# A graph attention layer: ring of 20 row tiles, a new order of the prologue, and the add of copied accumulators after weight 4

## The edit

The ring has 20 slots; the four last of them are the buffer of x (`xs`), reused once every tile of x is normalised, so x's last eight tiles are loaded again into `xm` for the end. x comes in six chunks instead of five and its statistics in other units. Two groups are normalised by GpSimd alone. The wide transposes (`c_wide`) and that of the minimum (`low`) stand at other places of TensorE's order. The row sum of y moves from VectorE to ScalarE, and the first bit test stands ahead of the mean's copy. The first super tile ends with two weight tiles in quarters instead of one. In super tiles 2 and 3 the add of the copied accumulators stands after weight 4 instead of after weight 2. Two loops over super tiles are written out. The branch for unusual inputs (not taken here) loads x anew.

```diff
@@ -36,16 +36,17 @@
     T = N // P
     GT = 4
     G = T // GT
-    CHUNK = (1, 1, 2, 2, 2)
+    CHUNK = (4, 4, 4, 4, 8, 8)
     C = len(CHUNK)
-    UNITS = ((0, 1), (1, 2), (2, 4), (4, 6), (6, 7), (7, 8))
+    UNITS = ((0, 1), (1, 2), (2, 3), (3, 4), (4, 6), (6, 8))
     ST = 8
     S = T // ST
     SC = ST * P
...
     HB = ST // 2
     QB = ST // 4
-    R = 16
+    R = 20
+    RX = 4
     WR = 8
     XN = 4
     D = F + 1
@@ -63,15 +64,15 @@
     FP16_TOP = 65000.0
     GB = 2
     GB0 = 4
-    LOW_AT = 3
+    LOW_AT = 4
     LAST = 4
-    LAST0 = 1
+    LAST0 = 2
     WARM = 30
-    WARM_TURN = (6, 14, 10)
+    WARM_TURN = (6, 14, 4)
 
     AHEAD = 8
 
-    COPY_AT, ELU_AT, ADD_AT, OUT_AT = 1, (9, 11, 13, 15), (2, 1, 2, 2), 20
+    COPY_AT, ELU_AT, ADD_AT, OUT_AT = 1, (9, 11, 13, 15), (2, 1, 4, 4), 20
...
@@ -121,7 +123,7 @@
         vf = sb("vf", [P, T])
         cp = sb("cp", [P, N])
         gs = sb("gs", [P, T, 2 * D], fp16)
-        ring = sb("ring", [P, R, SC], i32)
+        ring = sb("ring", [P, R - RX, SC], i32)
         junk = sb("junk", [P, 2, 2, SC], bf16)
         bits = sb("bits", [P, S * T // 2])
         w = sb("w", [P, WR, SC])
@@ -132,6 +134,14 @@
         rt = sb("rt", [P, ST])
         res = sb("res", [P, ST, F])
         en = sb("en", [P, ST, F])
+
+        late_slots = xs[:, :, :].rearrange("p (k t) f -> p k (t f)", k=RX).bitcast(i32)
+
+        def slots(n, k):
+
+            if n % R < R - RX:
+                return ring[:, n % R:n % R + k, :]
+            return late_slots[:, n % R - (R - RX):n % R - (R - RX) + k, :]
...
@@ -266,7 +279,7 @@
         def _(sp):
             at = 0
             for c in range(C):
-                b = slice(at * GT, (at + CHUNK[c]) * GT)
+                b = slice(at, at + CHUNK[c])
                 sp.dma_start(xs[:, b, :], x_v[:, b, :]).then_inc(x_in[c], 16)
                 at += CHUNK[c]
 
@@ -275,7 +288,11 @@
 
                     sp.wait_ge(w_ready, n - R + 1)
                     sp.wait_ge(bits_ready, (n - R) // 2 + 1)
-                sp.dma_start(ring[:, n % R, :], adjT[n]).then_inc(adj_in[n % R], 16)
+                if n == R - RX:
+
+                    sp.wait_ge(xn_pool, G)
+                    sp.wait_ge(xn_dve, len([g for g in range(G) if DVE_TILES[g]]))
+                sp.dma_start(slots(n, 1), adjT[n].unsqueeze(1)).then_inc(adj_in[n % R], 16)
             for half in range(2):
 
...
@@ -325,6 +343,7 @@
             pool.dma_start(cp[:, SC:N], scratch[:, :].rearrange("t q -> (t q)").partition_broadcast(P)).then_inc(c_in, 16)
 
             pool.dma_start(out_v[:, 0:(S - 1) * ST, :], x_v[:, 0:(S - 1) * ST, :]).then_inc(x_out, 16)
+            pool.dma_start(xm[:, :, :], x_v[:, (S - 1) * ST:T, :]).then_inc(x_late, 16)
             pool.wait_ge(x_out, 16)
             for s in range(S - 1):
 
...
@@ -390,6 +409,16 @@
             for g in range(G):
                 if g + 1 < G:
                     turn(g + 1)
+                if g == 3:
+
+                    pe.wait_ge(cq_ready, 1)
+                    c_wide(0)
+                    c_wide(1)
+                if g == LOW_AT:
+
+                    pe.wait_ge(low_ready, 1)
+                    pe.wait_ge(c_dve, 1)
+                    nc.tensor.transpose(ps[:, 7, 0:P], low[:, :].to_broadcast([P, P]), ident[:, :]).then_inc(low_turned, 1)
 
                 pe.wait_ge(yT_ready, g + 1)
 
@@ -401,17 +430,6 @@
                 last.then_inc(h_mm, 1)
                 if g == 1:
                     keep_warm(WARM_TURN[2])
-                if g == 2:
-
-                    pe.wait_ge(cq_ready, 1)
-                    c_wide(0)
-                    c_wide(1)
-                if g == LOW_AT:
-
-                    pe.wait_ge(low_ready, 1)
-                    pe.wait_ge(c_dve, 1)
-                    nc.tensor.transpose(ps[:, 7, 0:P], low[:, :].to_broadcast([P, P]),
-                                        ident[:, :]).then_inc(low_turned, 1)
 
             def products(s, first, jb, banks, ends=False):
                 if banks[0] == 0:
...
@@ -548,14 +566,14 @@
 
             def test_bits(s, pair, first):
 
-                for k in (2 * pair, 2 * pair + 1):
-                    act.wait_ge(adj_in[k % R], 16 * (s * (T // R) + (k // R + 1)))
+                n = s * T + 2 * pair
+                for k in (n, n + 1):
+                    act.wait_ge(adj_in[k % R], 16 * (k // R + 1))
                 if not (first and pair < 2):
 
                     act.wait_ge(bits_ready, s * (T // 2) + (pair - 1))
-                k = 2 * pair % R
-                nc.scalar.activation(junk[:, pair % 2, :, :], ring[:, k:k + 2, :], ACT.Square, bias=-0.5,
-                                     accum_out=bits[:, bass.ds(s * (T // 2) + pair, 1)]).then_inc(bits_ready, 1)
+                nc.scalar.activation(junk[:, pair % 2, :, :], slots(n, 2), ACT.Square, bias=-0.5,
+                                     accum_out=bits[:, s * (T // 2) + pair:s * (T // 2) + pair + 1]).then_inc(bits_ready, 1)
 
             deviations(0)
             deviations(1)
@@ -564,14 +582,14 @@
             rectify(1)
             read_h(0)
             deviations(3)
+            rectify(2)
+            deviations(4)
             read_h(1)
             act.wait_ge(h_act, 2)
             factors(slice(0, ST))
-            rectify(2)
-            deviations(4)
             rectify(3)
+            deviations(5)
             read_h(2)
-            deviations(5)
             rectify(4)
             act.wait_ge(c_turned, 1)
             nc.scalar.copy(cp[:, 0:SH], ps[:, 6, :]).then_inc(c_act, 1)
@@ -586,18 +604,24 @@
             act.wait_ge(consts_ready, 1)
             g_high(0)
             rectify(7)
+            read_h(5)
             g_high(1)
-            read_h(5)
             g_high(2)
             read_h(6)
             g_high(3)
+
+            act.wait_ge(yT_ready, G)
+            nc.scalar.activation(ysum_in[:, :], ysum[:, 0:G], ACT.Identity, accum_out=ysum[:, G:G + 1]).then_inc(ysum_sum, 1)
             read_h(7)
+            act.wait_ge(ysum_sum, 1)
+            nc.scalar.copy(square[:, :], ysum[:, G:G + 1].to_broadcast([P, P])).then_inc(ysum_ready, 1)
             act.wait_ge(h_act, G)
             factors(slice(ST, T))
             nc.scalar.activation(vf[:, RUN_GROUPS * GT:T], hs[:, RUN_GROUPS * GT:T, NS2], ACT.Exp, bias=bias_v[:, :],
                                  scale=-1.0).then_inc(v_ready, 1)
             g_high(4)
             g_high(5)
+            test_bits(0, 0, True)
 
             act.wait_ge(mean_mm, 1)
             nc.scalar.mul(mean_rows[:, 0:F], ps[:, 4, 0:F], MEAN).then_inc(mean_hi, 1)
@@ -636,7 +660,7 @@
 
             def rounds(s, first):
                 for jb in range(T):
-                    if jb % 2 == 1:
+                    if jb % 2 == 1 and not (first and jb == 1):
                         test_bits(s, jb // 2, first)
                     if first and jb + AHEAD < T:
                         g_high(jb + AHEAD)
@@ -646,13 +670,14 @@
                         elu_part(s - 1, ELU_AT.index(jb))
 
             rounds(0, True)
-            with act.Fori(1, S) as s:
+            for s in range(1, S):
                 rounds(s, False)
 
             act.wait_ge(w_in, 32)
             act.wait_ge(mean_mm, 1)
             nc.scalar.activation(square[:, :], wT_sb[:, :], ACT.Square, accum_out=norm2[:, :]).then_inc(norm_ready, 1)
-            nc.scalar.activation(xm[:, :, :], xs[:, (S - 1) * ST:T, :], ACT.Identity, bias=-1.0).then_inc(xm_ready, 1)
+            act.wait_ge(x_late, 16)
+            nc.scalar.activation(xm[:, :, :], xm[:, :, :], ACT.Identity, bias=-1.0).then_inc(xm_ready, 1)
             act.wait_ge(acc_free, S)
             act.wait_ge(out_done, 16 * (S - 1))
...
@@ -694,10 +719,10 @@
             first_of = [sum(CHUNK[:c]) for c in range(C)]
 
             def moments(g):
-                if g in first_of:
-
-                    dve.wait_ge(x_in[first_of.index(g)], 16)
                 for t in range(g * GT, (g + 1) * GT):
+                    if t in first_of:
+
+                        dve.wait_ge(x_in[first_of.index(t)], 16)
                     nc.vector.bn_stats(bst[:, t, :], xs[:, t, :]).then_inc(stats_step, 1)
 
             def aggregate(u):
...
@@ -748,25 +772,23 @@
             nc.vector.tensor_scalar(ww[:, NS2:NS2 + 1], ps[:, 7, 1:2], -1.0, None, ALU.mult).then_inc(ww_ready, 1)
             shifts(1)
             normalise(1)
+            aggregate(2)
             moments(3)
-            aggregate(2)
-            moments(4)
             shifts(2)
             normalise(2)
+            aggregate(3)
+            moments(4)
+            shifts(3)
+            normalise(3)
             moments(5)
-            normalise(3)
-            aggregate(3)
+            aggregate(4)
             moments(6)
-            shifts(3)
-            normalise(4)
-            aggregate(4)
+            shifts(4)
+            moments(7)
+            aggregate(5)
             split(1, slice(0, ST))
-            moments(7)
```

(33 more changed lines are left out.)

## The computation

```python
h = jnp.maximum(_layernorm(x, axis=-1), 0.0)
def _L0_gnn_ref(x, adj, W, a):          # x is h here
    h = x @ W
    s1 = h @ a[:128, 0]; s2 = h @ a[128:, 0]
    e = jax.nn.leaky_relu(s1[:, None] + s2[None, :], negative_slope=0.2)
    scores = jnp.where(adj > 0, e, -9e15)
    attention = jax.nn.softmax(scores, axis=1)
    return jax.nn.elu(attention @ h)
out = x + _L0_gnn_ref(h, adj, W, a)
```

## Where the time went without the edit

| what | value |
|---|---|
| time, median of 3 runs | 208.32 us (208.19 to 208.41) |
| the profiled execution | 208.61 us, of which the span is 206.9 us |
| TensorE (PE) busy | 195.0 us, 94% of the span |
| VectorE (DVE) busy | 191.8 us, 93% |
| ScalarE (ACT) busy | 169.5 us, 82% |
| moved by DMA | 74.83 MB, mean 362 GB/s |
| weights, line 808 | 124 instructions, 1275 ns each |
| first weight starts | 19.84 us |
| TensorE's first product of weights | 25.15 us |

### One profiled run, no edit

The page is one execution under the profiler, slowest core; times in us unless marked ns, Lnnn a source line. Parts: engine busy times, 40 slices in busy tenths (PEclk is TensorE's granted clock), DMA queues, the critical chain, the costliest instruction groups (busy, mean ns, idle before and its releaser), DMA issues.

```text
span 206.9 us, 5892 instructions
## 1 busy us (share of the span) xinstructions
PE 195.0 (94%) x2251; PEld 179.0 (86%) x2251; DVE 191.8 (93%) x301; ACT 169.5 (82%) x273; POOL 18.7 (9%) x42
## 2 busy tenths in 40 slices
PE   6879899999999799999999999999999999999990
PEld 6769789999889699999999899999998999999980
DVE  1889999999999999999999799999996999999974
ACT  2367979999999889999565899999465999996652
POOL 1585012000000000001000000010000000010033
PEclk9999999999999999999999999999999999999997
DMA  6999977999999999999999999999999999997002
GB/s 149 370 418 418 419 291 253 389 392 399 415 420 412 420 416 422 416 418 416 329 401 419 417 420 420 420 420 373 360 418 419 420 421 420 420 418 195 1 0 103
DMA packets 20642, 74.83 MB, mean 362 GB/s; under 512 B 2436, under 2 KB 2704, under 8 KB 20368
## 3 DMA queue, kind: packets, MB, share of 16 engines
q1 hardware_dynamic: 19440, 69.74, 83.8%
q0 software_dynamic: 752, 4.73, 7.8%
q10 hardware_dynamic: 432, 0.13, 0.3%
HBM read 72.48 MB, written 3.68 MB: 368 GB/s over the span
## 4 chain that ended last, share of the span: by engine, by line
PE 66%; DVE 12%; DMA 9%; ACT 6%; issue 3%; POOL 2%; SPq 0%; DVEq 0%; POOLq 0%
PE ps L434 40%; PE ps L437 21%; DMA ring<-in_adjT 6%; DVE w L808 6%; PE ps L399 3%; ACT junk L557 3%; DMA xs<-in_x 3%; DVE gs L815 2%; POOL w L317 1%; ACT gs L547 1%; PE ps L362 1%; DVE acc L848 1%; ACT w L530 1%; PE ps L436 1%; DVE res L898 1%
## 5 line engine op out<-in xcount | busy, mean ns | idle before, releaser
L434 PE MATMUL ps<-gs,w 128*128 128x258 f16 x1024 | 173.7, 273 | 1.6 <-DVE acc L848 1.1
L437 PE MATMUL ps<-gs,w 128*128 128x129 f16 x1024 | 172.9, 220 | 0.0
L808 DVE SCALAR_TENSOR_TENSOR w<-cp,cqp,ring 128x1024 f32<-128x1024 f32 (+1 forms) x124 | 151.5, 1275 | 0.7 <-PE ps L437 0.5
L557 ACT ACTIVATE junk<-ring 128x2048 bf16<-128x2048 int32 x64 | 121.5, 1899 | 11.3 <-issue 10.0
L434 PEld LDWEIGHTS ps<-gs,w 128*128 128x128 f16 x1024 | 99.9, 98 | 15.7 <-DVE w L808 1.3
L437 PEld LDWEIGHTS ps<-gs,w 128*128 128x128 f16 x1024 | 100.0, 98 | 0.5
L332 POOL DMA_DIRECT2D out<-en x3 | 2.6, 879 | 147.4 <-DVEq L866 147.4
L557 ACT ACTIVATION_READ_ACCUMULATOR junk<-ring (+1 forms) x64 | 12.0, 187 | 0.0
L701 DVE BATCH_NORM_STATS2 bst<-xs 128x6 f32<-128x128 f32 x32 | 6.9, 277 | 4.7 <-DMA xs<-in_x 4.7
L547 ACT ACTIVATE gs<-hs,vf 128x129 f16<-128x129 f32 x32 | 11.2, 392 | 0.0
L815 DVE SCALAR_TENSOR_TENSOR gs<-hs,vf,gs 128x129 f16<-128x129 f32 x32 | 10.9, 344 | 0.0
(11 more groups left out here) (81 smaller groups left out, 73.3 us busy)
## 6 DMA issues: line engine op xcount, KB each, us to landing
ring<-in_adjT SPq DMA_DIRECT2D x128, 512.0 KB, 14.8
xs<-in_x SPq DMA_DIRECT2D x3, 512.0 KB, 6.4
cp<-c_scratch POOLq DMA_DIRECT2D x1, 1536.0 KB, 9.4
out<-in_x POOLq DMA_DIRECT2D x1, 1536.0 KB, 14.5
out<-en POOLq DMA_DIRECT2D x3, 512.0 KB, 8.5
xs<-in_x SPq DMA_DIRECT2D x2, 256.0 KB, 3.8
out<-res SPq DMA_DIRECT2D x2, 256.0 KB, 2.0
wT_sb<-in_wT ACTq DMA_DIRECT2D x1, 64.0 KB, 4.5
```

Of the source, the lines that this page charges most:

```text
L434: nc.tensor.matmul(ps[:, i, 0:2 * D], hi, gs[:, jb, :], start=(jb == 0), stop=False)
L437: last = nc.tensor.matmul(ps[:, i, 0:D], lo, gs[:, jb, 0:D], start=False, stop=(jb == T - 1))
L557: nc.scalar.activation(junk[:, pair % 2, :, :], ring[:, k:k + 2, :], ACT.Square, bias=-0.5, accum_out=bits[:, bass.ds(s * (T // 2) + pair, ...
L808: nc.vector.scalar_tensor_tensor(w[:, jb % WR, :], cp[:, bass.ds(s * SC, SC)], cqp[:, jb, 1:2], ring[:, jb % R, :], ALU.max, ALU.mult).the ...
```

## On the chip

Slower: a run takes 1.3% more time than it did.

The changed kernel takes 211.08 us, median of 6 runs (210.76 to 211.75); the kernel before takes 208.39 us (208.19 to 208.50, 6 runs). The ratio is 1.0133, 95% interval 1.0116 to 1.0151: 2.7 us slower. The forecast of 209.9 us had the direction, and the time lies 0.18 us above its range. The profiled execution took 210.80 us, near the fastest of the six, with a span of 209.1 us against 206.9 us; so the traces account for 2.2 us of the 2.7.

The account below looks back on a forecast made before the run. VectorE was taken to bound the first super tile, TensorE the rest from about 71 us. Sum: 208.3 - 0.35 - 0.1 + 0.2 + 2.1, less 0.2 for loop steps, gave 209.9 us, range 208.2 to 210.9.

Parts of the forecast that it names:

- the removed work: VectorE's path before the first boundary: row sum and its copy, 0.15 and 0.23 us, removed, about 0.35 us gained.
- an earlier first weight: Prologue: two normalised tiles move to GpSimd, wide transposes wait one more TensorE turn; first weight 0.1 us earlier, ±0.5.
- loop steps: Four dropped loop steps, counted as 0.2 us less in the sum.
- the early bit test: On ScalarE ahead of the mean's copy; may hold VectorE back by 0.2 us.
- VectorE sets the pace up to the first boundary, TensorE after it: VectorE limits the first super tile; from about 71 us TensorE never starves and ends near 201 us.
- At the boundary into super tile 2 two weights of 1.2 us stand in the way: 1.3 us lost: First add would end at 115.7 us, while TensorE is done at 114.45 us and needs it: 1.3 us lost.
- At the next boundary weight 4 waits for the buffer of weight 28 (there are eight buffers), free 1.0 us before TensorE's end: 0.9 us lost: Boundary into super tile 3: after that buffer frees, a 1.2 us weight and 0.65 us add leave 0.9 us lost.
- The term of 2.1 us for both boundaries: Boundaries into super tiles 2 and 3, add after weight 4: together 2.2 us, less about 0.1 for existing waits.
- The transfers bring nothing, as VectorE had no idle time behind their gap: The ring of 20 fills a gap in the transfers, but VectorE had no idle time behind it there.

## Looking back

### Why the forecast had the direction and missed the size

The main cause of the 2.7 us is the place of one add. In super tiles 2 and 3 VectorE added the low half to the copied accumulators after weight 4 instead of after weight 2, and TensorE, which may not begin the next super tile before that add, stood idle 1.37 and 1.13 us at the two boundaries. With the add put back after weight 2 and all else as changed the kernel took 208.91 us beside 208.67 us for the kernel before (ratio 1.0012, against 1.0133 with the whole change); with the add alone moved in the kernel before it took 210.76 us, a ratio of 1.0114.

The forecast of 209.9 us was 1.2 us short. It had this mechanism, with 2.1 us for it; by the ratios of the two runs just named it cost 2.4 to 2.5 us. The larger miss is the rest of the change: my terms for it add up to a gain of 0.45 us (0.35 for the removed work, 0.1 for an earlier first weight, 0.2 for loop steps, less 0.2 for the early bit test), and the runs showed no gain, 0.25 us of loss at a ratio of 1.0012 (1.0001 to 1.0024), and nothing at a ratio of 0.9997 (0.9983 to 1.0012) with 224 unused bytes that bring the transfers back to their old rate. What is left of the 1.2 us is a start from 208.3 instead of 208.39 us, and rounding.

Point by point:

- *VectorE sets the pace up to the first boundary, TensorE after it.* Held. In every trace with the add after weight 2 TensorE took 129.9 us from there to its last product.
- *At the boundary into super tile 2 two weights of 1.2 us stand in the way: 1.3 us lost.* Held: 1.33 us between TensorE's end and its resumption.
- *At the next boundary weight 4 waits for the buffer of weight 28 (there are eight buffers), free 1.0 us before TensorE's end: 0.9 us lost.* Held in kind: VectorE waited 1.89 us for TensorE there, began weight 4 0.93 us before TensorE's end, and 1.09 us were lost. The run with the add after weight 3, whose buffer is free early, took 208.75 us (ratio 1.0006), so it is the step from weight 3 to weight 4 that costs. The term of 2.1 us for both boundaries was a little small: 2.35 us in the trace, and 2.26 us in the trace of the kernel before with the add alone moved. The times of that kernel (2.0 to 2.8 us by the interval of its ratio) do not rule 2.1 us out.
- *0.35 us less work for VectorE before the first boundary.* Held as work: from the first weight to TensorE's first product of super tile 1 it was 71.15 - 19.84 = 51.31 us before and 70.92 - 19.92 = 51.00 us after. No hold-up by the early bit test showed, which I had put at 0.2 us.
- *The first weight 0.1 us earlier, give or take 0.5.* This step failed in its sign. The first weight began at 19.92 us, and at 19.91 to 20.51 us in the other traces with the new prologue, against 19.39 to 19.85 us in the three with the old one. Ahead of it VectorE copies the wide transposes. These are the timelines of GpSimd, TensorE and VectorE in the changed kernel, and VectorE's same copy in the kernel before:

```profile
14.66 5.42 POOL L335 TENSOR_SCALAR w<-xs,rstd,shift 128x128 f32<-128x128 f32 x12 [1.19 <-DVE shift L739]
...
16.12 0.31 DVE L759 SCALAR_TENSOR_TENSOR cqp<-cqf,cqp 128x16 f16<-128x16 f32 x1
...
16.46 0.66 PE L381 MATMUL ps<-ident,w 128*128 128x128 f32 x4 [1.39 <-POOL w L335]
16.96 1.04 PE L387 MATMUL ps<-ident,cqp 128*128 128x128 f32 x8
...
18.03 0.69 DVE L795 COPY cp<-ps 128x512 f32<-128x512 f32 x1 [0.84 <-PE ps L387]
```

```profile
18.04 0.68 DVE L773 COPY cp<-ps 128x512 f32<-128x512 f32 x1
```

  VectorE, with two tiles less to normalise, is ready for the copy 0.84 us before it can begin, and begins it no earlier than before. It waits for the wide transposes on TensorE. They now stand behind the turn of group 4, whose tiles GpSimd makes alone; GpSimd waits 1.19 us for the shifts of groups 4 and 5, which come as one unit, and TensorE 1.39 us for GpSimd. The chain is read from the traces; no run took the new prologue apart. The wait for GpSimd explains only part of it: VectorE has the transposes' input (`cqp`) ready at 16.43 us, so without that wait they could have begun some 0.5 us earlier, not 1.39.
- *Four dropped loop steps, 0.2 us less.* Not seen: TensorE took 129.89 us from the first boundary to its end with the loops of VectorE and ScalarE as loops, and 129.89 us with them written out. TensorE set the pace there, and its own loop over super tiles was a loop in both.
- *The transfers bring nothing, as VectorE had no idle time behind their gap.* The gap was closed and nothing came of it. What I left out was that the changed kernel's transfers would be slower, 410 instead of 420 GB/s, with a new buffer of 32 bytes that moves the ring and others. By itself such a shift cost the kernel before 0.27% (0.05 to 0.49%).

In the profiled execution the parts add up: TensorE's first product of super tile 1 came 0.23 us earlier, the two gaps cost 2.35 us, and the end after the last product took 0.08 us more, together 2.2 us. The prediction had 1.65 unrounded: the boundaries were 0.25 us too small in it, the 0.2 for the loops never came, and the rest is the end and rounding. Up to the first boundary it had a gain of 0.25 us, close to the 0.23 us of this execution, but by luck: the early bit test cost nothing and the first weight came later. The median of the six runs lies further above the kernel before, by half a microsecond. The profiled execution was one of the fastest of its six, and its first weight one of the earliest of the five with the new prologue. Their mean is 20.15 us against 19.69 us for the three with the old one, 0.46 us later, which would more than take back the 0.31 us of saved work; but the two latest (20.51 and 20.42 us) were taken in executions 0.2 to 0.3 us above the median of their kernel, so 0.46 us is a rough figure. How the 0 to 0.25 us that all but the placement costs divides between the later first weight and the slower transfers stays open.

The Trainium skill says in "Perfetto Trace Analysis", section Optimization Strategy, that one should look for the gaps on the engine to be kept busy within the regime at hand and find which semaphore ends them. The trace agrees: VectorE was 92% busy after the change as against 93% before, and only TensorE's two gaps and what ended them tell what happened.

### What to carry to other kernels

An engine's idle time in front of a hand-over can be the reserve that makes the hand-over punctual. VectorE waited about 2 us at each boundary so that the add could start the moment its input was there; filling that time with two more weights gave back nothing, as TensorE had no use for weights that early, and cost the punctuality. Before work is moved ahead of a hand-over, ask when the consumer needs it, and which buffer the moved work has to wait for: weight 3 had one that was free early, weight 4 had one that the consumer itself released only near its end.

### What the hardware showed unexpectedly

The rate of large loads can hang on a shift of 32 bytes in the layout of a kernel's buffers. In windows of 10 us with steady transfers, loads of 128 rows of 4096 bytes ran at 417 to 420 GB/s in the kernel before and at 406 to 412 GB/s once 32 unused bytes moved its ring and the buffers behind them. In the changed kernel with the add after weight 2 they ran at 407 to 413 GB/s, and at 417 to 421 GB/s (410 in the last window, up to 185 us) once 224 more bytes made the shift 256. The busy share of the DMA engines was 1.02 to 1.03 in all of these windows, so a glance at it shows nothing.

The Trainium skill states in "DMA: Bandwidth & Descriptors", section How a descriptor splits into AXI transactions, that a descriptor not starting on a multiple of 256 bytes has its first transaction start at the boundary below, and that the bytes fetched ahead of it cost beats. By its count a row of 4096 bytes that starts 32 bytes off would take 129 beats instead of 128, an estimate of 0.8%, and the runs show 2.4%. The traces do not bear it out as the cause either. Four loads of super tile 2 went to x's buffer at byte 16512, which is 128 bytes off a multiple of 256 and did not move. They ran at 419 GB/s in one of two otherwise equal kernels and at 410 GB/s in the other, where the ring and the buffers ahead of it, from the statistics on, stood 224 bytes lower; and where they ran at 419 a packet took 159 ns, as it did into the ring on a multiple of 256. So the measurement decides: the shift changes the rate, and the landing address of a load is not what does it alone. Shifts other than by 32 and 256 bytes were not tried.
